# A sixteen-sequence macaron block on eight cores: the first outer stage prepares its ternary weights another way, and both ends are reordered

### What does this kernel compute?

```python
def ternary_linear(x, w):                       # the outer stages
    alpha = mean(abs(w))
    w_t = sign(w) * (abs(w) > 0.5 * alpha)
    x_norm = x / (sqrt(mean(x * x)) + 1e-8)
    return x_norm @ w_t.T
def ffn(x, w_up, w_down):                       # w_up (512, 128), w_down (128, 512)
    return ternary_linear(gelu(ternary_linear(x, w_up)), w_down)

x = x + 0.5 * ffn(layernorm(x), w_up, w_down)   # first outer stage
x = x + eight_blocks(layernorm(x))              # linear attention and a gelu MLP, D = 128, FF = 512
x = x + 0.5 * ffn(layernorm(x), w_up, w_down)   # last outer stage
```

### What was edited?

The two raw weight matrices are turned on TensorE straight from their loads, into two halves of one PSUM tensor. ScalarE makes signs and absolute values of the turned matrices, and one VectorE pass each writes the ternary weights into their final place; `below`, `keep_up` and `keep_down` go. z of chain 0 is computed on VectorE ahead of the threshold (before: ScalarE, with a `shift` term). The rows of biases are prepared on GpSimd (before: ScalarE and VectorE). The sums of squares on TensorE go between the third and fourth chunk of the down products, and `mean_square` and `rms` of chain 1 come earlier in both outer stages. There are fewer fillers at the start and more at the end. The diff, cut to its core (declarations and constants are left out):

```diff
@@ -395,13 +393,14 @@
         pe.wait_ge(s.abs_sums, w + 1)
         pe.matmul(m.ps_vo[1 - w][:, 0:1], m.ones[:, 0:P], m.abs_row[:, w:w + 1], start=True, stop=True).then_inc(s.abs_total, 1)
-    def prepare_ternary(w):
-
-        ps = (m.ps_h[1], m.ps_vo[0])[w]
-        pe.wait_ge(s.ternary, w + 1)
+    def prepare_raw(w):
+        pe.wait_ge((s.up_loaded, s.down_loaded)[w], DMA)
+        if w == 0:
+            pe.wait_ge(s.ident_loaded, DMA)
         for c in range(FC):
-            last = pe.transpose(ps[:, c * P:(c + 1) * P], m.tern[:, w, c * P:(c + 1) * P], m.ident[:, :])
-        last.then_inc(s.ternary_turned, 1)
+            last = pe.transpose(m.ps_h[1][:, (FC * w + c) * P:(FC * w + c + 1) * P], m.raw_tern[:, w, c * P:(c + 1) * P],
+                                m.ident[:, :])
+        last.then_inc(s.raw_turned, 1)
...
@@ -625,7 +622,10 @@
         pe.wait_ge(F.z_hi[c], F.n)
         if F.first:
-            pe.wait_ge(s.up_kept, 1)
+            pe.wait_ge(s.ternary, 1)
+            if c == 1:
+                pe.wait_ge(s.signs, 2)
+                pe.wait_ge(s.abs_up, 1)
         else:
             pe.wait_ge(F.x_in[c], X_STEPS[c])
@@ -639,53 +639,57 @@
             if k % 2 == 1:
                 last.then_inc(F.up[c], 1)
-    def outer_down(F, c, j):
-
-        if j == 0 and F.first:
-            pe.wait_ge(s.down_kept, 1)
+    def outer_down(F, c, j, chunks=range(FC)):
+        if j == 0 and F.first and 0 in chunks:
+            pe.wait_ge(s.ternary, 2)
             if c == 1:
-
                 pe.wait_ge(s.par_kept, 1)
-        for k in range(FC):
+        for k in chunks:
             if j == 0:
                 pe.wait_ge(F.gelu[c], FC * (F.n - 1) + k + 1)
             last = pe.matmul(m.ps_vo[c][:, j * P:(j + 1) * P], m.h[c][:, k, j * P:(j + 1) * P], m.downT[:, k, :],
-                             start=k == 0, stop=k == FC - 1)
-        last.then_inc(F.down[c], 1)
-
...
         last.then_inc(F.ssq[c], 1)
     ones_set()
-    keep_warm(m.ps_h[0], 1, 12)
+    keep_warm(m.ps_h[0], 1, 10)
+    prepare_raw(0)
     prepare_total(0)
-    keep_warm(m.ps_h[0], 1, 8)
+    keep_warm(m.ps_h[0], 1, 2)
+    prepare_raw(1)
+    keep_warm(m.ps_h[0], 1, 4)
     turn(fin, 0)
-    prepare_ternary(0)
     prepare_total(1)
-    keep_warm(m.ps_h[0], 1, 2)
+    keep_warm(m.ps_h[0], 1, 1)
     outer_up(fin, 0)
-    keep_warm(m.ps_k[0], 0, 4)
+    keep_warm(m.ps_k[0], 0, 2)
     turn(fin, 1)
-    prepare_ternary(1)
     prepare_par()
+    keep_warm(m.ps_k[0], 0, 1)
     outer_up(fin, 1)
-    outer_down(fin, 0, 0)
-    squares(fin, 0)
+    outer_down(fin, 0, 0, (0, 1, 2))
+    squares_part(fin, 0, 0)
+    squares_part(fin, 0, 1)
+    outer_down(fin, 0, 0, (3,))
     outer_down(fin, 0, 1)
+    squares_part(fin, 1, 0)
+    squares_part(fin, 1, 1)
     outer_down(fin, 1, 0)
-    squares(fin, 1)
     outer_down(fin, 1, 1)
     keep_warm(m.ps_h[0], 1, 3)
     for l in range(LAYERS):
@@ -741,22 +745,26 @@
     back_x1_half(7, 1, 1)
     keep_warm(m.ps_vo[0], 0, 1)
     back_x(8, 0)
-    keep_warm(m.ps_vo[0], 0, 5)
+    keep_warm(m.ps_vo[0], 0, 6)
     turn_z2(7, 1)
     keep_warm(m.ps_vo[0], 0, 1)
     back_x_half(1, 0)
+    keep_warm(m.ps_vo[0], 0, 2)
     back_x_half(1, 1)
+    keep_warm(m.ps_vo[0], 0, 6)
+    turn(fout, 0)
     keep_warm(m.ps_vo[0], 0, 2)
-    turn(fout, 0)
-    keep_warm(m.ps_vo[0], 0, 3)
     outer_up(fout, 0)
+    keep_warm(m.ps_vo[0], 0, 1)
     turn(fout, 1)
     outer_down(fout, 0, 0)
     outer_up(fout, 1)
     outer_down(fout, 0, 1)
-    squares(fout, 0)
-    outer_down(fout, 1, 0)
-    squares(fout, 1)
+    squares_one(fout, 0)
+    outer_down(fout, 1, 0, (0, 1, 2))
+    squares_part(fout, 1, 0)
+    squares_part(fout, 1, 1)
+    outer_down(fout, 1, 0, (3,))
     outer_down(fout, 1, 1)
...
@@ -782,36 +790,23 @@
         act.dma_start(m.raw_tern[:, 1, :], d.w_down).then_inc(s.down_loaded, DMA)
     def abs_sums(w):
-
-        act.wait_ge((s.up_loaded, s.down_loaded)[w], DMA)
-        act.activation(m.abs_terms[:, w, :], m.raw_tern[:, w, :], ACT.Abs, accum_out=m.abs_row[:, w:w + 1]).then_inc(s.abs_sums, 1)
+        act.wait_ge((s.up_loaded, s.raw_turned)[w], (DMA, 2)[w])
+        act.activation(m.abs_terms[:, w, :], (m.raw_tern[:, 0, :], m.ps_h[1][:, FF:2 * FF])[w], ACT.Abs,
+                       accum_out=m.abs_row[:, w:w + 1]).then_inc(s.abs_sums, 1)
+
+    def abs_up():
+        act.wait_ge(s.raw_turned, 1)
+        act.activation(m.abs_up[:, :], m.ps_h[1][:, 0:FF], ACT.Abs).then_inc(s.abs_up, 1)
+
+    def signs(w):
+        act.wait_ge(s.raw_turned, w + 1)
+        act.activation(m.signs[:, w, :], m.ps_h[1][:, w * FF:(w + 1) * FF], ACT.Sign).then_inc(s.signs, 1)
     def ln_eps():
         load_exp_and_ln()
         act.wait_ge(s.consts, ALL_CONSTS)
         act.activation(m.ln_eps[:, :], m.zeros[:, 0:1], ACT.Ln, bias=m.eps[:, 0:1]).then_inc(s.ln_eps, 1)
-
-    def keep_up():
-        act.wait_ge(s.ternary_turned, 1)
-        act.activation(m.upT[:, :, :].rearrange("p c d -> p (c d)"), m.ps_h[1][:, 0:FF], ACT.Copy).then_inc(s.up_kept, 1)
-
-    def normal(F, c):
-
-        act.wait_ge(F.shift, 1)
-        for j in range(BLK):
-            last = act.activation(m.fz[c][:, j, :], m.x_tm[c][:, j, :], ACT.Identity, bias=m.scale[c][:, SHIFT, j:j + 1],
-                                  scale=m.scale[c][:, ALPHA, j:j + 1])
-        last.then_inc(F.z[c], 1)
-
-    def bias_rows():
-
-        rows = slice(0, LO_ROW + LAYERS)
-        act.wait_ge(s.bias_loaded, 8 * DMA)
-        act.activation(m.bias_in[rows, ROW_K:ROW_Q + 1, :], m.bias_in[rows, ROW_K:ROW_Q + 1, :], ACT.Copy,
-                       bias=1.0).then_inc(s.bias_steps, 1)
-        act.wait_ge(s.bias_steps, 1)
-        act.activation(m.bias[:, :, :], m.bias_in[:, :, :], ACT.Copy).then_inc(s.bias_steps, 1)
...
@@ -938,10 +933,11 @@
     load_raw()
     load_tables(GELU)
     abs_sums(0)
+    abs_up()
+    signs(0)
     abs_sums(1)
-    normal(fin, 0)
     z_hi(fin, 0)
-    keep_up()
+    signs(1)
     gelu(fin, 0, 0)
     gelu(fin, 0, 1)
     z_hi(fin, 1)
@@ -952,7 +948,6 @@
         gelu(fin, 1, k)
     square(fin, 1)
     ln_eps()
-    bias_rows()
     for l in range(LAYERS):
         if l == 0:
...
         dve.wait_ge(s.abs_total, w + 1)
-        dve.tensor_scalar(m.thr[:, w, :], m.half_mean[:, :], m.ps_vo[1 - w][:, 0:1], None, ALU.mult).then_inc(s.thresholds, 1)
-
-    def below(w):
-
+        dve.tensor_scalar(m.thr[:, w:w + 1], m.half_mean[:, :], m.ps_vo[1 - w][:, 0:1], None, ALU.mult).then_inc(s.thresholds, 1)
+
+    def ternary(w):
+        if w == 0:
+            dve.wait_ge(s.abs_up, 1)
         dve.wait_ge(s.thresholds, w + 1)
-        dve.tensor_scalar(m.below[:, w, :], m.raw_tern[:, w, :], m.thr[:, w, 1:2], None,
-                          ALU.is_lt).then_inc(s.below, 1)
-
-    def ternary(w):
-
-        dve.wait_ge(s.below, w + 1)
-        dve.scalar_tensor_tensor(m.tern[:, w, :], m.raw_tern[:, w, :], m.thr[:, w, 0:1], m.below[:, w, :],
-                                 ALU.is_gt, ALU.subtract).then_inc(s.ternary, 1)
+        dve.wait_ge(s.signs, w + 1)
+        dve.scalar_tensor_tensor((m.upT, m.downT)[w][:, :, :].rearrange("p c d -> p (c d)"), (m.abs_up[:, :], m.abs_terms[:, 1, :])[w],
+                                 m.thr[:, w:w + 1], m.signs[:, w, :], ALU.is_gt, ALU.mult).then_inc(s.ternary, 1)
     def keep_par():
         dve.wait_ge(s.par_turned, 1)
         dve.tensor_copy(m.par[:, :], m.ps_vo[1][:, 0:NPAR]).then_inc(s.par_kept, 1)
-
-    def keep_down():
-        dve.wait_ge(s.ternary_turned, 2)
-        dve.tensor_copy(m.downT[:, :, :].rearrange("p c d -> p (c d)"), m.ps_vo[0][:, 0:FF]).then_inc(s.down_kept, 1)
...
@@ -1254,20 +1241,6 @@
         dve.wait_ge(F.alpha[c], 2 * F.n - 1)
         dve.reciprocal(sc[:, ALPHA, :], sc[:, DEN, :]).then_inc(F.alpha[c], 1)
-    def shift(F, c):
-
-        sc = m.scale[c]
-        dve.wait_ge(F.alpha[c], 2 * F.n)
-        dve.scalar_tensor_tensor(sc[:, SHIFT, :], m.fmv[c][:, :, 0], -1.0, sc[:, ALPHA, :], ALU.mult,
-                                 ALU.mult).then_inc(F.shift, 1)
-
-    def bias_low_rows():
-
-        lo_rows = slice(LO_ROW, LO_ROW + LAYERS)
-        dve.wait_ge(s.bias_steps, 2)
-        dve.tensor_tensor(m.bias[lo_rows, :, :], m.bias_in[lo_rows, :, :], m.bias[lo_rows, :, :].bitcast(F32),
-                          ALU.subtract).then_inc(s.bias_ready, 1)
...
@@ -1341,39 +1314,35 @@
     outer_stats(fin, 0)
     outer_means(fin, 0)
+    denominator(fin, 0)
+    alpha(fin, 0)
+    outer_z(fin, 0)
     thresholds(0)
-    denominator(fin, 0)
-    below(0)
-    alpha(fin, 0)
-    shift(fin, 0)
     ternary(0)
     outer_stats(fin, 1)
     outer_means(fin, 1)
     z_lo(fin, 0)
-    thresholds(1)
-    below(1)
     denominator(fin, 1)
     alpha(fin, 1)
     outer_z(fin, 1)
+    thresholds(1)
     ternary(1)
     z_lo(fin, 1)
     square_low(fin, 0)
-    keep_down()
     add_low(fin, 0)
+    keep_par()
     add_high(fin, 0)
-    keep_par()
     square_low(fin, 1)
```

(71 more changed lines are left out.)

### What did one profiled run look like?

One profiled execution on the slowest core, in us unless ns is written; L12 is line 12 of the kernel. 1 busy time (PEld: TensorE's weight loads), 2 busy tenths in 40 slices (PEclk: granted clock), 3 DMA queues, 4 the chain that ended last, 5 costly groups with the idle time before them and its releaser, 6 DMA issues.

```text
span 192.0 us, 3856 instructions; the slowest of 8 cores (190.6 to 192.0 us)
## 1 busy us (share of the span) xinstructions
PE 178.9 (93%) x1241; PEld 157.5 (82%) x1241; DVE 140.3 (73%) x564; ACT 139.4 (73%) x283; POOL 55.3 (29%) x124
## 2 busy tenths in 40 slices
PE   7899899999999999999999999999999999998892
PEld 7889788987888788888878897989798979887792
DVE  0687897669766976697678857875887588757583
ACT  2568189489958985898589858985898589846260
POOL 3221423232323322332233222332233133314211
PEclk9999999999999999999999999999999999999699
DMA  4376667746000000000000000000000000000001
GB/s 110 82 179 167 163 163 177 165 133 174 2 5 0 0 3 0 0 0 5 0 0 3 2 0 0 5 0 0 0 3 0 0 2 3 0 0 3 0 0 56
DMA packets 12195, 7.72 MB, mean 40 GB/s; under 512 B 1032, under 2 KB 11024, under 8 KB 12176
## 3 DMA queue, kind: packets, MB, share of 16 engines
q1 hardware_dynamic: 11504, 6.95, 14.2%
q10 hardware_dynamic: 672, 0.52, 1.0%
HBM read 7.21 MB, written 0.26 MB: 39 GB/s over the span
## 4 chain that ended last, share of the span: by engine, by line
PE 37%; DVE 14%; DMA 14%; ACT 13%; SPq 7%; issue 7%; POOL 5%; POOLq 0%; DVEq 0%; ACTq 0%
DMA w<-in_W 12%; PE ps_h L565 9%; PE ps_vo L590 7%; ACT L772 4%; PE ps_vo L601 3%; POOL rstd L1514 3%; PE ps_h L551 3%; PE ps_h L449 3%; PE ps_h L512 2%; DVE y L1139 2%; PE ps_h L522 2%; ACT x_fm L905 2%; SPq L347 2%; SPq L356 2%; DMA qkv<-in_Wk 2%
## 5 line engine op out<-in xcount | busy, mean ns | idle before, releaser
L772 ACT ACT_TABLE_LOAD x34 | 43.6, 1283 | 2.4 <-issue 1.8
L1514 POOL TENSOR_TENSOR rstd<-mv,minus_half 128x1 f32<-128x1 f32 x48 | 25.8, 548 | 52.5 <-DVE mv L1154 52.5
L880 ACT ACTIVATE h<-ps_h,par 128x256 f32<-128x256 f32 x64 | 26.8, 470 | 7.9 <-PE ps_h L565 3.9
L420 PE MATMUL ps_k<-ones 128*128 128x128 f32 x200 | 25.5, 277 | 0.0
L420 PEld LDWEIGHTS ps_k<-ones 128*128 128x128 f32 x200 | 23.7, 192 | 0.0
L565 PE MATMUL ps_h<-x_fm,w 128*128 128x256 f32 x96 | 23.4, 380 | 0.0
L1161 DVE TENSOR_SCALAR z<-y,mv,rstd 128x128 f32<-128x128 f32 x48 | 16.4, 344 | 4.3 <-POOL rstd L1514 3.0
L565 PEld LDWEIGHTS ps_h<-x_fm,w 128*128 128x128 f32 x96 | 17.0, 191 | 1.6
L590 PE MATMUL ps_vo<-w,h 128*128 128x128 f32 x128 | 17.1, 277 | 0.0
L590 PEld LDWEIGHTS ps_vo<-w,h 128*128 128x128 f32 x128 | 16.0, 195 | 1.3 <-issue 1.3
L1146 DVE BATCH_NORM_STATS2 st<-y 128x6 f32<-128x128 f32 x48 | 14.1, 294 | 0.8
(11 more groups left out here) (166 smaller groups left out, 434.1 us busy)
## 6 DMA issues: line engine op xcount, KB each, us to landing
w<-in_W SPq DMA_DIRECT2D x16, 256.0 KB, 3.5
qkv<-in_Wk SPq DMA_DIRECT2D x8, 64.0 KB, 3.1
qkv<-in_Wq SPq DMA_DIRECT2D x8, 64.0 KB, 3.0
qkv<-in_Wv SPq DMA_DIRECT2D x8, 64.0 KB, 3.1
wo<-in_Wo SPq DMA_DIRECT2D x8, 64.0 KB, 2.3
raw_tern<-in_w_up ACTq DMA_DIRECT2D x1, 256.0 KB, 4.4
x_tm<-in_x SPq DMA_DIRECT2D x2, 128.0 KB, 4.6
raw_tern<-in_w_down ACTq DMA_DIRECT2D x1, 256.0 KB, 5.5
```

The costliest lines, as they stand in the source:

```text
L420: pe.matmul(ps[:, 2 * SEQ * bank:2 * SEQ * bank + P], m.ones[:, 0:P], m.ones[:, 0:P], start=True, stop=True)
L772: act.preload_act_table_set(name)
L880: act.activation(m.h[c][:, k, :], m.ps_h[c][:, k * SEQ:(k + 1) * SEQ], ACT.Gelu_apprx_tanh, bias=m.par[:, col:col + 1]).then_inc(s.gelu_h[ ...
L1514: pool.tensor_tensor(m.rstd[i][c][:, j:j + 1], m.mv[i][c][:, j, 1:2], m.minus_half[:, 0:1], ALU.pow).then_inc((s.rstd1, s.rstd2)[i][c], 1)
```

### What were the times without the change?

| what | before |
|---|---|
| time, median of 3 runs (lowest to highest) | 193.77 us (193.72 to 193.88) |
| the profiled execution: its own time | 193.85 us |
| its span on the slowest core (core 7) | 192.0 us |
| spans of cores 0 to 7 | 191.3, 190.6, 190.7, 191.5, 191.5, 191.5, 191.5, 192.0 us |
| mean granted TensorE clock of cores 0 to 7 | 1.000, 0.997, 0.997, 1.000, 0.999, 0.999, 0.999, 0.991 |
| busy share: TensorE, VectorE, ScalarE, GpSimd | 93%, 73%, 73%, 29% |
| granted clock on core 7, 177 to 180 and 180 to 183 us | 0.80 and 0.63; 1.00 in the stretches read at either end |

### What was predicted before the run?

The prediction took a chain of short dependent steps in the first and last outer stages as the bound. Its terms, 1.0 + 0.45 + 0.25 = 1.7 us, took 193.77 us to 192.1 us, range 191.2 to 193.2 us.

### Faster or slower?

New time over old: 0.9952, so close to no change.

| kernel | median | lowest to highest | ratio to before, 95% interval |
|---|---|---|---|
| before, 14 runs | 193.75 us | 193.24 to 193.98 | |
| changed, 13 runs | 192.84 us | 192.04 to 193.36 | 0.9952 (0.9937 to 0.9967) |

The change gains 0.9 us (0.0048 x 193.75), where 1.7 us was forecast. The profiled execution took 192.49 us and its slowest core, core 1, spans 190.7 us.

What follows compares the result with a forecast made beforehand.

Steps and rivals of the forecast that it cites:

- First stage, 1.0 us: First outer stage: earlier up weights, no copy of the down weights, sums split off; 1.0 us carried into the layers.
- 0.68 us of bias work leaves VectorE: First stage: bias work of 0.68 us goes from VectorE besides; no gain of its own in the sum.
- Moving chain 1's power ahead in GpSimd's order: First stage, on GpSimd: said to cost chain 0 little; no size given.
- Last stage, 0.45 us: Last outer stage: chain 1's squares and mean square split and moved up save 0.4 and 0.2, less 0.15 us for fillers.
- The clock, 0.25 us: Last stage, core 7 at clock 0.50, span 0.5 us above other long cores: more fillers may remove that, counted half.
- The way to the other side: Fillers hold chain 0 back, GpSimd's bias work delays its powers and slows VectorE: gains eaten, 194.3 us; slower: 0.08.
- The rival's other half: Last stage: six fillers ahead of the last turn, and those between the two halves, hold chain 0 back; no separate size.

### Why was the prediction right in its direction and too high by nearly half?

The kernel went from 193.75 us to 192.84 us (0.9952, interval 0.9937 to 0.9967). The forecast was 192.1 us, a gain of 1.7 us; it was 0.9 us. The range of 191.2 to 193.2 us held it.

**Main cause of what was measured.** The new preparation of the ternary weights and the split sums made the first stage 1.06 us shorter on cores that kept their clock, and the reordered last stage 0.37 us shorter: measured with each part alone, by the mean span of such cores over 12 and 11 runs. Together they brought 1.25 us (191.03 to 189.78 us). The change kept more from being won by one of its own steps, the preparation of the bias rows on GpSimd. With that step alone back on ScalarE and VectorE the kernel took 191.50 us, 0.9892 of before (0.9874 to 0.9911), against 0.9952: about 1.2 us. The step acts in two ways. It lengthens VectorE's instructions beside it (z of chain 1 0.94 us for 0.60 us, the ternary pass 1.08 us for 0.75 us, the square 1.43 us for 0.69 us); net of what it gives back further on, this is worth 0.65 us on cores that keep their clock. And TensorE, held back by VectorE, is busy for 2.74 to 3.60 us of the 4 us from 12 to 16 us, where it is busy for 3.86 to 4.00 us with the step put back; after such a stretch a core's clock falls to half in many runs. A core falls in 8 of 13 runs of the changed kernel, at 1.3 us in its span, and in 0 of 4 with the step put back. That these falls of the changed kernel lie in the first stage is read from two close relatives, since its own trace has none: the kernel with the same first stage and the old last one, and the changed kernel with two more fillers in the first stage. All three falls in their traces stand there. The link from TensorE's waits to the falls rests on these traces; which waits decide stays open.

**First stage, 1.0 us: the size was right by luck, the way to it was not.** The forecast had the first gelu 0.7 us earlier, z of chain 1 where it was, and the mean square of chain 0 1.0 us earlier. Over eight cores the gelu came 1.1 us earlier, z 0.4 us, the mean square 0.5 us. The steps ahead of GpSimd's work gained more than forecast and those beside it less. With the bias rows put back the mean square came 1.7 us earlier. The prediction named "0.68 us of bias work leaves VectorE" besides, and gave it no size. It was worth 0.5 us behind the mean square: GpSimd's power for the first layer, 1.23 us beside VectorE's bias subtraction, takes 0.70 us without it, and x_fm ahead of layer 1 came 1.0 us earlier. But the same work, now on GpSimd, cost 1.2 us ahead of the mean square, in a stretch where VectorE has no slack (busy for 3.91 of 4 us). Moving chain 1's power ahead in GpSimd's order did cost little, as forecast: it ended at 20.08 us, 0.02 us after the input of chain 0's next power was ready.

**Last stage, 0.45 us: right.** The order and the split sums were worth 0.40 us from the last x_fm to the last residual (12.36 to 11.96 us). With the last stage alone changed the kernel took 0.9975 of before.

**The clock, 0.25 us: a step that failed.** The forecast looked at TensorE's clock in the last stage only and counted half of the 0.5 us by which core 7 stood out. The last stage went as hoped: with that stage alone changed, runs with a fall went from 19 of 23 to 1 of 11. But the forecast took the first stage for safe. With the first stage alone changed, 10 of 12 runs had a fall; in the trace it stands at 18.7 to 22.1 us, where the down product of chain 1 takes 3.59 us for 2.03 us. The price also grew: a fallen core was 0.7 us behind the others before and is 1.3 us behind now. In the mean the falls took 0.3 us before (193.63 us over all runs, 193.32 us over those without a fall) and take 0.4 us now (192.72 and 192.34 us), so this term took 0.1 us and did not give 0.25 us.

**A term that was left out: the cores do not gain alike.** The sum moved every core by the same amount. In the runs without a fall the slowest core stood 0.4 us above the mean of the cores before and 0.7 us after, so of the 1.25 us only 0.98 us reached the time. In the trace of the changed kernel the slowest core is one that waited for the identity matrix before it could turn the raw weights (0.47 us), a wait that the change added; how much of the 0.3 us it makes stays open. With 0.98 us less 0.1 us of falls the sum is the 0.9 us measured.

**The way to the other side.** The prediction named GpSimd's bias work as part of its strongest rival, at 194.3 us. That mechanism was real, and alone in the old kernel it gave 194.21 us, 1.0027 of before. It should have been a term of the sum, not only the rival. The rival's other half, fillers that hold chain 0 back, did not show: from the last x_fm to the turning of z the cores take 2.78 us after and 2.83 us before.

The Trainium skill (SBUF — State Buffer, section "SBUF: two separate sides") states that VectorE and GpSimd share one port pair as an exclusive lock. By its rule a VectorE operation with two inputs in SBUF shuts out a GpSimd operation that reads SBUF, or is shut out by it, for the whole instruction; whichever starts first has the pair. The traces agree in kind for the instructions with two tensors as inputs. The square took 1.43 us and 1.41 us beside GpSimd's subtraction and 0.68 us alone. An estimate by the lock alone: the square, issued at 14.06 us beside an instruction that ends at 14.94 us, would end 0.68 us later, at 15.62 us; it ended at 15.49 us, so 0.1 us off. The ternary pass took 1.08 us where GpSimd's copy had started first, and 0.74 us where it had itself started first, and there the copy took 1.07 us and not 0.61 us. z, which has one tensor as input, does not fit: by the same working it would end at 13.18 us (12.58 us, the end of GpSimd's instruction, and 0.60 us), and it ended at 12.67 us. How GpSimd's work lengthens z, and by less than such a wait, stays open.

### What carries over to other kernels?

Work that moves to GpSimd is free only where VectorE has slack: look at what VectorE does in those microseconds, and put the surplus into the sum. The contention works both ways, so look also at which GpSimd instruction the work stood beside when it was on VectorE. Removing work from the path thins out TensorE too, and a stretch whose clock was safe with the old waits has to be judged anew with the new ones. On several cores read the spans and clocks of all cores over many runs, since the slowest core takes whichever disturbance is left.

### What did the runs show of the hardware that had not been expected?

- The clock fell while TensorE was busy, at 18.7 us, some microseconds after the stretch in which it had waited (2.1 us idle between 8 and 16 us), and stayed at 0.50 for 3.4 us. The Trainium skill (TensorE: Matmul & The Clock Gate, section "Part 1: The HAM clock gate") says that the throttled state is the default and that activity releases it. The runs agree that the falls come with waits, yet another core with 2.1 us of idle time in the same stretch kept its clock, and 0.5 us more of fillers in the largest wait did not lower the number of falls (10 of 11 runs against 8 of 13).
- VectorE and GpSimd slow each other, and which one pays depends on the order. A GpSimd power on 128x2 elements took 0.70 us, and 1.19 to 1.23 us beside a VectorE subtraction on 8x512 elements; that had been in the kernel before all along.
- The order of two loads on one queue moved a landing by far more than the issue: with the identity first, x landed at 4.7 to 7.1 us on the eight cores and not at 3.3 to 4.6 us, and the kernel took 194.8 us.
- The same kernel's cores differ by up to 1.7 us at the end of layer 8 (174.0 to 175.7 us in the trace of the changed kernel), and nearly all of it is there before the first layer (20.3 to 21.9 us).
